# A fused patch-embedding, attention and expert layer on one core: the router's products as strips of columns, its softmax in two parts

## The chip, the core and the metric

The kernel runs on one core of a Trainium2 chip (trn2). The metric is the device time of one execution in microseconds (us). A core has five engines with streams of their own: TensorE (PE, matrix products into PSUM), VectorE (DVE), ScalarE (ACT), GpSimd (POOL) and SyncE (SP, which here only issues DMAs). They order themselves by semaphores. PEld is the loading of weights into PE, which runs beside its products.

## What is computed

32 images of 3x96x96 become 37 tokens of 256 numbers each (36 patches and a class token), to which 128 text tokens are joined: 165 tokens an image, 5280 in all. A layer of attention follows and a layer of eight experts, in which each expert takes the 660 tokens with the highest probability for it. Cut to what matters here:

```python
h = h + attn(layernorm(h))            # 16 heads, causal, every fourth key column masked
z = layernorm(h)
xn = z * rsqrt(mean(z * z) + EPS) * norm_weight
logits = xn @ router_w.T + router_b   # 256 -> 8 experts
probs = softmax(logits, axis=-1)
gates, idx = top_k(probs.T, 660)      # per expert
...                                   # expert layers on xn[idx], scattered back, divided by the sum of gates
```

## The kernel before

The work is written out by hand, one stream for each engine, with a semaphore for each hand-over. There are four stages: the patch embedding, the attention rounds, the search for each expert's 660 tokens, and the experts.

The attention runs in rounds, one for each image b from 0 to 31, written in `round_of(b)` of PE, DVE and the loops of the others. Two images make a pair n = b // 2, and 330 tokens are three tiles of A = 110. A round of PE holds the products of image b + 2 (`queries`, `keys`, `values`, L880, L890, L899), the row scores of image b + 1 (L918, L921), from which DVE takes the row maxima (L1351), the key scores of image b (`key_scores`, L944, four groups), whose exponentials ACT takes (L719) and whose future keys POOL zeroes (`zero_future`, L560), and last the mixing with the values (`mix_values`, L963). The mixing has two halves, `mix_values(b, 0)` and `mix_values(b, 1)`; each puts products of 32 weight columns into four groups of 32 partitions of a PSUM bank. After each half DVE forms the head outputs (`heads_out`: reciprocal L1362, product L1366).

Queries and keys must be packed before the scores: SP copies them to Qp and Kp with nine DMAs a round (`pack`, L375 and L379), and after these in the same queue the row maxima (`pack_max`, L384). `key_scores(b, 0)` waits for the row maxima of its image.

Odd rounds also carry the next-but-one pair's transposes (L870, copied by ACT into `xnT`, L690) and the route of the next pair; even rounds carry the output projection of the pair before (L973) and its residual sum (L1324). `route(n)` (L1012) multiplies the normalised tokens of pair n with G, the router's matrix with the norm weight folded in and centred. For the first two pairs it stands in round 0. For the others it stands in an odd round, between the last key scores and the mixing. The tokens are the weights there and the eight router columns are streamed:

```python
for r in range(RT):                   # 3 tiles of 110 tokens
    for k in range(KD):               # 2 halves of the 256 features
        mm = pe.matmul(bank(at_bank)[0:A, at_col + r * NE:at_col + (r + 1) * NE],
                       xnT[:, n % 2, k, r * A:(r + 1) * A], G[:, k, :], ...)
```

DVE then scales the result by the spread of each token and adds a constant (`router_part`, L1398), ahead of `heads_out`. Later POOL makes logits of it (`logits`, called by `scale2`, L531 and L534), three tiles a pair into L.

When the last round is over, DVE waits for all 16 pairs' logits and does the softmax of all 48 tiles of 8 at once: maximum (L1483), subtraction (L1486), exponential on ACT (L775), sum, reciprocal and product (L1488, L1490, L1493). ACT's exponential stands behind `ln2_apply` of the last pair (L736), which POOL multiplies with the norm weight (L543). PE transposes the probabilities (L1138); DVE splits their bits into a top half (L1497) and a low half (L1498) and makes the keys R of the top half (L1500). The search has ten steps; in each, DVE counts keys below four candidates (L1512) and ACT below three (L788), PE adds up the counts (L1143), and DVE picks a digit (L1527) and the next candidates. The low half is made negative in step 0 (L1516) and used after step 4.

Of the kernel before, what the change touches and what calls it, by code (L numbers as in the profile page):

```python
# [18 lines left out]
D = 256  # L19
# [38 lines left out]
PAIR = 2 * T  # L58
PADC = PAIR + 4
# [69 lines left out]
def build(nc, xT, wl, h0, addrows, clsrows, minus, watt, wpT, vecs, rowv, w1, w2, const_f, const_b, out):  # L129
    ctx = ExitStack()  # L130
    with ctx:
# [36 lines left out]
        G = sb("G", [128, KD, NE])  # L168
# [67 lines left out]
        with ExitStack() as early:  # L236
# [6 lines left out]
            bpe = sb1("bpe", [128, DL])  # L243
            bvB, bpB = sb1("bvB", [128, KD, A]), sb1("bpB", [128, KD, A])
# [87 lines left out]
        def route_place(n):  # L332
            return (2, SCRATCH + n * RT * NE) if n < 2 else (4, 0)
# [119 lines left out]
        def _(pool):  # L453
# [25 lines left out]
            def rstd1(n):  # L479
# [12 lines left out]
                if n >= 3:  # L492
                    pool.wait_ge(u_ready, RT * (n - 2))
                    apart(pool)
# [172 lines left out]
        def _(act):  # L667
# [15 lines left out]
            def copy_xnT(n):  # L683
                for c in range(KD):
                    act.wait_ge(t1_done, 2 * n + c + 1)
                    if c == 0 and n >= 2:
                        act.wait_ge(q_done, 2 * n - 2)
                        act.wait_ge(xnK_ready, 2 * n - 2)
                        act.wait_ge(route_done, n - 1)
                    act.activation(xnT[:, n % 2, c, 0:PAIR], bank(7 - c)[:, 0:PAIR], ACT.Copy).then_inc(xnT_ready, 1)  # L690

# [46 lines left out]

            ln1_apply(0)
# [6 lines left out]
            for b in ROUNDS:  # L746
# [104 lines left out]
        def _(pe):  # L851
# [51 lines left out]
            def row_scores(n, i, free):  # L903
                q = n % 3
                if i == 0:
                    pe.wait_ge(qk_packed[q], 144 * (n // 3 + 1))
                    if n >= 5 and n % 2 == 1:
                        pe.wait_ge(u_ready, RT * (n // 2 + 1))
# [39 lines left out]
            def mix_values(b, c):  # L948
# [5 lines left out]
                if c == 0 and b == 1:  # L954
                    pe.wait_ge(u_ready, RT * 2)
# [48 lines left out]
            def route(n):  # L1004
                pe.wait_ge(router_ready, 2)
                pe.wait_ge(xnT_ready, 2 * n + 2)
                if n >= 2:
                    pe.wait_ge(u_ready, RT * (n - 1))
                at_bank, at_col = route_place(n)
                for r in range(RT):  # L1010
                    for k in range(KD):
                        mm = pe.matmul(bank(at_bank)[0:A, at_col + r * NE:at_col + (r + 1) * NE],  # L1012
                                       xnT[:, n % 2, k, r * A:(r + 1) * A], G[:, k, :],
                                       start=(k == 0), stop=(k == KD - 1))
                mm.then_inc(route_done, 1)

# [54 lines left out]
            def round_of(b):  # L1071
# [64 lines left out]
            pe.wait_ge(probs_ready, 1)  # L1136
# [140 lines left out]
        def _(dve):  # L1277
# [42 lines left out]
            def residual(p, r):  # L1320
                dve.wait_ge(proj_done, RT * p + r + 1)
                dve.wait_ge(bp_added, RT * p + r + 1)
                dve.wait_ge(u_ready, RT * p + r + 1)
# [68 lines left out]

            def router_part(n):
                dve.wait_ge(route_done, n + 1)
                dve.wait_ge(spread_ready, n + 1)
                at_bank, at_col = route_place(n)
                for r in range(RT):
                    dve.scalar_tensor_tensor(U[0:A, n, r, :], bank(at_bank)[0:A, at_col + r * NE:at_col + (r + 1) * NE],  # L1398
                                             spread[0:A, n % 3, r:r + 1], bpe[0:A, D:DL], ALU.mult, ALU.add)\
                       .then_inc(u_ready, 1)  # L1400

            def round_of(b):
# [61 lines left out]
                if u == 1 and n >= 1 and n + 1 < NPAIR:  # L1464
                    router_part(n + 1)
# [16 lines left out]
            dve.wait_ge(logit_ready, NPAIR)  # L1482
            dve.tensor_reduce(SEL[0:A, 0:NT], L[0:A], AX.X, ALU.max).then_inc(sm_chain, 1)  # L1483
            dve.wait_ge(sm_chain, 1)
            top = SEL[0:A, 0:NT].rearrange("p (b o) -> p b o", o=1).to_broadcast([A, NT, NE])
            dve.tensor_tensor(L[0:A], L[0:A], top, ALU.subtract).then_inc(sm_shift, 1)  # L1486
            dve.wait_ge(sm_exp, 1)
            dve.tensor_reduce(SEL[0:A, NT:2 * NT], L[0:A], AX.X, ALU.add).then_inc(sm_chain, 1)  # L1488
            dve.wait_ge(sm_chain, 2)
            dve.reciprocal(SEL[0:A, 2 * NT:3 * NT], SEL[0:A, NT:2 * NT]).then_inc(sm_chain, 1)  # L1490
            dve.wait_ge(sm_chain, 3)
            inv = SEL[0:A, 2 * NT:3 * NT].rearrange("p (s k o) -> p s k o", k=NK, o=1).to_broadcast([A, SEG, NK, NE])
            dve.tensor_tensor(pr_t[0:A, :].rearrange("p (k e s) -> p s k e", k=NK, e=NE),  # L1493
                              L[0:A].rearrange("p (s k) e -> p s k e", k=NK), inv, ALU.mult).then_inc(probs_ready, 1)
# [3 lines left out]
            dve.tensor_scalar(low_half.bitcast(U32), bits, 0x7fff, None, ALU.bitwise_and).then_inc(bits_split, 1)  # L1498
# [9 lines left out]
            def search_step(step, keys):  # L1508
# [5 lines left out]
                if step == 0:  # L1514
                    dve.wait_ge(bits_split, 2)
# [315 lines left out]
```

## Time and profile before

| | us |
|---|---|
| median of 3 runs | 807.24 |
| lowest and highest | 804.72 and 810.0 |
| the profiled execution | 809.98 |
| its span, from the first to the last instruction | 808.2 |
| PE busy in the span | 722.6 |
| DVE busy in the span | 577.4 |
| POOL busy in the span | 399.3 |
| ACT busy in the span | 384.6 |

The profiled execution lies 2.7 us above the median of the runs, and 1.8 us of it lie around the span. Times in the rows count from the start of the span. Engines overlap, so a share of busy time says nothing of what an edit there is worth; the wait that ends last does. PE's products are pipelined: a row's duration of one pass is longer than the distance from one pass to the next. A float32 product shows as two passes in the trace and as one row in the order of the program.

### The profile page before, as it was taken

To read this page: it belongs to the slowest core of one execution; us is meant where nothing else is said; L and a number is where in the kernel's file an instruction comes from. 1 tells how busy PE (TensorE), PEld (TensorE's weight loads), DVE (VectorE), ACT (ScalarE), POOL (GpSimd) and SP (SyncE) were. 2 spreads that over 40 slices of the span, in tenths; PEclk is the share of its full clock that TensorE was granted. 3 is DMA by queue.
4 is the path that set the end of the run, shared out by engine and by line. 5 is a ranking of instruction groups with operands and counts; after the bars stand their busy time and mean duration, and the time that the engine had idled before them with its cause. 6 is when DMAs were issued, how large, how long until landed. Compare 5 with 4: busy or idle time off the path is not lost.

```text
span 808.2 us, 18719 instructions
## 1 busy us (share of the span) xinstructions
PE 722.6 (89%) x6762; PEld 664.5 (82%) x6762; DVE 577.4 (71%) x1383; ACT 384.6 (48%) x826; POOL 399.3 (49%) x582
## 2 busy tenths in 40 slices
PE   6899999999999999999997113599999999999994
PEld 5778889888888988888975013599999999999993
DVE  0355878888878877887875678758778787787451
ACT  0223445545445545545533371163745747466460
POOL 4323455565656656556644360314553736447334
PEclk9998999999999999999999655589999999999998
DMA  9856566687678677568661621103434344333123
GB/s 303 228 98 90 87 100 131 123 122 119 123 116 125 106 104 98 107 107 126 109 96 36 222 94 52 35 12 92 132 56 142 54 133 102 83 95 50 31 24 34
DMA packets 80999, 82.80 MB, mean 102 GB/s; under 512 B 35737, under 2 KB 73863, under 8 KB 80780
## 3 DMA queue, kind: packets, MB, share of 16 engines
q1 hardware_dynamic: 67132, 65.34, 41.0%
q0 software_dynamic: 11840, 11.12, 8.6%
q10 hardware_dynamic: 1936, 5.15, 2.1%
q8 instruction: 54, 0.88, 0.5%
q14 instruction: 37, 0.30, 0.2%
HBM read 35.02 MB, written 16.22 MB: 63 GB/s over the span
## 4 chain that ended last, share of the span: by engine, by line
PE 82%; DVE 5%; issue 5%; DMA 4%; POOL 1%; ACT 1%; SPq 1%; POOLq 0%; DVEq 0%; ACTq 0%
PE ps_all L1212 15%; PE ps_all L1232 14%; PE ps_all L963 10%; PE ps_all L944 7%; PE ps_all L973 5%; PE ps_all L921 5%; PE ps_all L880 5%; PE ps_all L918 3%; PE ps_all L890 3%; PE ps_all L899 3%; DVE r_arena L1512 2%; PE ps_all L1176 2%; PE ps_all L1012 2%; DMA H<-emb 2%; PE ps_all L1246 1%
## 5 line engine op out<-in xcount | busy, mean ns | idle before, releaser
L560 POOL TENSOR_SCALAR_AFFINE_SELECT r_arena<-r_arena 126x660 f32<-126x660 f32 x128 | 98.4, 769 | 153.6 <-ACT r_arena L719 153.6
L653 POOL DMA_INDIRECT out<-r_arena x48 | 83.4, 1737 | 114.6 <-DVE r_arena L1691 102.6
L1351 DVE TENSOR_REDUCE mx<-ps_all 128x4 f32<-128x504 f32 (+1 forms) x160 | 105.4, 670 | 24.6 <-PE ps_all L921 24.1
L719 ACT ACTIVATE r_arena<-ps_all 126x660 f32<-126x660 f32 x128 | 92.3, 721 | 62.8 <-PE ps_all L944 61.5
L1362 DVE RECIPROCAL r_arena<-ps_all 128x165 f32<-128x165 f32 x64 | 76.1, 1189 | 34.0 <-PE ps_all L963 34.0
L1713 DVE TENSOR_TENSOR hT_lo<-r_arena,hT_hi 128x330 fp32r<-128x330 f32 x128 | 63.3, 501 | 40.7 <-ACT r_arena L821 40.7
L640 POOL DMA_INDIRECT xe<-xn_rows,r_arena x48 | 59.9, 1249 | 61.2 <-issue 34.3
L944 PE MATMUL ps_all<-Qp,Kp 98*126 98x166 f32 x512 | 85.3, 290 | 4.9 <-ACT r_arena L719 3.2
L921 PE MATMUL ps_all<-Kp,Qp 96*65 96x56 f32 (+1 forms) x512 | 89.1, 293 | 0.0
L819 ACT ACTIVATE hT_hi<-ps_all,vec_s 128x330 fp32r<-128x330 f32 x128 | 68.8, 538 | 38.0 <-PE ps_all L1212 37.3
L1212 PE MATMUL ps_all<-xeT_hi,W_hi 128*128 128x330 f32 x256 | 83.6, 326 | 1.1 <-DVE xeT_lo L1705 1.1
L1212 PE MATMUL ps_all<-xeT_lo,W_hi 128*128 128x330 f32 x256 | 82.7, 323 | 0.0
L1212 PE MATMUL ps_all<-xeT_hi,W_lo 128*128 128x330 f32 x256 | 82.1, 321 | 0.0
L1232 PE MATMUL ps_all<-hT_hi,W_hi 128*128 128x330 f32 x256 | 81.6, 319 | 0.0
L697 ACT ACTIVATE q_hi<-ps_all,vec_s 128x166 fp32r<-128x166 f32 x64 | 22.1, 396 | 124.0 <-PE ps_all L880 124.0
L1232 PE MATMUL ps_all<-hT_hi,W_lo 128*128 128x330 f32 x256 | 80.6, 315 | 0.0
L1232 PE MATMUL ps_all<-hT_lo,W_hi 128*128 128x330 f32 x256 | 80.4, 314 | 0.0
L944 PEld LDWEIGHTS ps_all<-Qp,Kp 98*126 98x126 f32 x512 | 69.6, 192 | 10.8 <-ACT r_arena L719 6.9
L921 PEld LDWEIGHTS ps_all<-Kp,Qp 96*65 96x65 f32 (+1 forms) x512 | 67.0, 167 | 5.7
L821 ACT ACTIVATE r_arena<-ps_all,vec_s 128x330 f32<-128x330 f32 x128 | 67.9, 530 | 0.0
L963 PE MATMUL ps_all<-r_arena,V 126*32 126x165 f32 x1024 | 63.1, 319 | 0.6 <-DVE H L1398 0.6
L963 PE MATMUL ps_all<-r_arena,cf 126*32 126x165 f32 x1024 | 61.9, 315 | 0.0
(192 smaller groups left out, 1688.5 us busy)
## 6 DMA issues: line engine op xcount, KB each, us to landing
H<-w SPq DMA_DIRECT2D x16, 1024.0 KB, 6.4
Qp<-q_hi SPq DMA_DIRECT2D x64, 166.0 KB, 3.9
Kp<-k_hi SPq DMA_DIRECT2D x128, 63.0 KB, 4.1
Qp<-q_lo SPq DMA_DIRECT2D x32, 166.0 KB, 4.6
out<-H SPq DMA_DIRECT2D x16, 330.0 KB
xn_rows<-r_arena SPq DMA_DIRECT2D x16, 330.0 KB
Kp<-k_lo SPq DMA_DIRECT2D x64, 63.0 KB, 4.1
H<-h SPq DMA_DIRECT2D x11, 346.5 KB, 3.9
```

The source lines that it names most:

```text
L560: pool.affine_select(PT[0:S, g, :, :], PT[0:S, g, :, :], [[0, 4], [STEP - 1, T]], ALU.is_ge, 0.0, base=STEP - 2, channel_multiplier=-STEP) ...
L653: pool.indirect_dma_start(rows_out, bass.IndirectOffsetOnAxis(tok[0:A, e % NTB, a:a + 1], 0), yw[0:A, a, :], None, bounds_check=NTOK - 1, ...
L719: act.activation(PT[0:S, g, :, :].rearrange("p (k h) t -> p k h t", k=2), pair[:, :, :, 0:T], ACT.Exp, scale=float(HD) ** -0.5).then_inc(e ...
L819: act.activation(hT_hi[:, f, j * HALF:(j + 1) * HALF], bank(n % 4)[:, 0:HALF], ACT.Gelu, bias=b1_s[:, e, f:f + 1]).then_inc(gelu_done, 1)
L821: act.activation(h_raw[:, n % 4, :], bank(n % 4)[:, 0:HALF], ACT.Gelu, bias=b1_s[:, e, f:f + 1]).then_inc(gelu_done, 1)
L921: mm = pe.matmul(dst[0:rows, 2 * j * cols:2 * (j + 1) * cols].rearrange("p (w s) -> p w s", w=2), Qp[0:MROW, q, h, at_row:at_row + rows], ...
L944: mm = pe.matmul(dst[0:S, j * TE:(j + 1) * TE], Kp[0:MROW + 2, q, h, g % 2, :], Qp[0:MROW + 2, q, h, :], start=(j == 0), stop=(j == 1), sk ...
L963: mm = pe.matmul(dst, lhs, PT[0:S, 2 * c + w, j, :], start=(w == 0 and part == 0), stop=(w == 1), skip_group_check=True)
L1212: mm = pe.matmul(bank(n % 4)[:, 0:HALF], w[:, k, f * 128:(f + 1) * 128], x[:, k, cols], start=(i == 0), stop=(i == len(terms) - 1))
L1232: mm = pe.matmul(bank(4 + c)[:, 0:HALF], w[:, f, c * 128:(c + 1) * 128], h[:, f, cols], start=(i == 0), stop=(i == len(terms) - 1))
L1351: dve.tensor_reduce(dst, src, AX.X, ALU.max).then_inc(max_ready, 1)
L1362: dve.reciprocal(rS[:, c, :], bank(2 + c)[:, T:2 * T]).then_inc(rs_sum, 1)
```

## The change

From pair 2 on, the route's operands change places: the router's columns, widened with zeros from 8 to 32 (G is now part of `G_all`, whose other columns DVE sets to zero once), are the weights, and 110 tokens are streamed. The three tiles of a pair go to three groups of 32 partitions of bank 4, strip by strip. The result stands with experts in rows; so DVE copies it to SBUF (`copy_route`), PE transposes it back between the halves of the mixing (`turn_route`), and only then DVE does `router_part`, now between the two `heads_out`. The counts of the semaphores that guard bank 4 follow (`route_count`, `turn_count`, `z_count`, `u_count`).

The softmax is done for the first 45 tiles and for the last 3 apart. Maximum and subtraction of the first part stand right after DVE's last full round, its exponential on ACT in the round after, its sum, reciprocal and product after DVE's last round; then the second part follows, whose exponential ACT does ahead of the last `ln2_apply`. The mask that cuts the low half of the bits moves from ahead of R into step 0 of the search, and the product on it from step 0 to step 1.

```diff
+        def route_count(n):
+            return n + 1 if n < 2 else 2 * n - 1
+        def turn_count(n):
+            return 2 * n
+        def z_count(n):
+            return 4 * n - 1
+        def u_count(n, r=RT - 1):
+            return RT * n + r + 1 if n < 2 else z_count(n) + r + 1
...
             def route(n):
...
+                if n >= 2:
+                    for k in range(KD):
+                        for r in range(RT):
+                            mm = pe.matmul(bank(4)[32 * r:32 * r + 32, 0:A], G_all[:, k, :],
+                                           xnT[:, n % 2, k, r * A:(r + 1) * A],
+                                           start=(k == 0), stop=(k == KD - 1), skip_group_check=True)
+                    mm.then_inc(route_done, 1)
+                    return
...
+            def turn_route(n):
+                pe.wait_ge(u_ready, z_count(n))
+                pe.transpose(bank(4)[0:A, 128:128 + 96], zT[:, :], ident[0:96, 0:96]).then_inc(route_done, 1)
...
                     mix_values(b, 0)
+                    if u == 1 and n >= 1 and n + 1 < NPAIR:
+                        turn_route(n + 1)
                     mix_values(b, 1)
...
             def router_rows():
                 dve.wait_ge(vec_in, 16)
+                dve.memset(G_all[:, :, NE:32], 0.0)
...
+            def copy_route(n):
+                dve.wait_ge(route_done, route_count(n))
+                dve.tensor_copy(zT[:, :], bank(4)[0:96, 0:A]).then_inc(u_ready, 1)
...
-                if u == 1 and n >= 1 and n + 1 < NPAIR:
-                    router_part(n + 1)
+                late_route = u == 1 and n >= 1 and n + 1 < NPAIR
+                if late_route:
+                    copy_route(n + 1)
...
                     heads_out(b, 0)
+                if late_route:
+                    router_part(n + 1)
+                if has_s:
                     heads_out(b, 1)
...
+                if b == B:
+                    exp_logits(0)
...
+            exp_logits(1)
             ln2_apply(NPAIR - 1)
-
-            act.wait_ge(sm_shift, 1)
-            act.activation(L[0:A, :, :], L[0:A, :, :], ACT.Exp).then_inc(sm_exp, 1)
...
             for b in ROUNDS:
                 round_of(b)
...
+                if b == B - 1:
+                    shift_logits(0)
+            scale_probs(0)
+            shift_logits(1)
+            scale_probs(1)
...
-            dve.tensor_scalar(low_half.bitcast(U32), bits, 0x7fff, None, ALU.bitwise_and).then_inc(bits_split, 1)
...
                 if step == 0:
+                    dve.tensor_scalar(low_half.bitcast(U32), bits, 0x7fff, None, ALU.bitwise_and).then_inc(bits_split, 1)
+                if step == 1:
                     dve.wait_ge(bits_split, 2)
```

`shift_logits(i)` is the maximum and subtraction of part i, `scale_probs(i)` its sum, reciprocal and product, `exp_logits(i)` its exponential; the operations are those of before.

PE in an odd round, from the last key scores (L944) over the route (L1012) and the mixing (L963) to the next queries (L880), before:

```order
L944 MATMUL ps_all<-Qp,Kp 126x166 x4
L1012 MATMUL ps_all<-G,xnT 110x8 x6
L963 MATMUL ps_all<-r_arena,V 32x165 x4
L963 MATMUL ps_all<-r_arena,cf 32x165 x4
L963 MATMUL ps_all<-r_arena,V 32x165 x4
L963 MATMUL ps_all<-r_arena,cf 32x165 x4
L963 MATMUL ps_all<-r_arena,V 32x165 x4
L963 MATMUL ps_all<-r_arena,cf 32x165 x4
L963 MATMUL ps_all<-r_arena,V 32x165 x4
L963 MATMUL ps_all<-r_arena,cf 32x165 x4
L880 MATMUL ps_all<-xnT,W_s 128x166 x4
```

The same stretch of PE in the changed kernel, where L960 are the key scores, L1028 the strips, L979 the mixing and L1043 the turn:

```order
L960 MATMUL ps_all<-Qp,Kp 126x166 x4
L1028 MATMUL ps_all<-xnT,G 32x110 x6
L979 MATMUL ps_all<-r_arena,V 32x165 x4
L979 MATMUL ps_all<-r_arena,cf 32x165 x4
L979 MATMUL ps_all<-r_arena,V 32x165 x4
L979 MATMUL ps_all<-r_arena,cf 32x165 x4
L1043 MATMUL ps_all<-cf,zT 110x96
L979 MATMUL ps_all<-r_arena,V 32x165 x4
L979 MATMUL ps_all<-r_arena,cf 32x165 x4
L979 MATMUL ps_all<-r_arena,V 32x165 x4
L979 MATMUL ps_all<-r_arena,cf 32x165 x4
L896 MATMUL ps_all<-xnT,W_s 128x166 x4
```

The six products of the route change shape from 110x8 to 32x110, and one product of 110x96 stands new in the middle of the mixing.

DVE in the same odd round, from the statistics of the second norm (L1292, L1299) over the router sums (L1398) and the head outputs (L1362, L1366) to the next row maximum (L1351), before:

```order
L1292 BN_STATS st<-H 110x6 x3
L1299 BN_AGGR mv<-st 110x2 x3
L1398 SCALAR_TENSOR_TENSOR H<-ps_all,spread,bpe 110x8 x3
L1362 RECIPROCAL r_arena<-ps_all 128x165
L1366 TENSOR_TENSOR r_arena<-ps_all,r_arena 128x165
L1362 RECIPROCAL r_arena<-ps_all 128x165
L1366 TENSOR_TENSOR r_arena<-ps_all,r_arena 128x165
L1351 TENSOR_REDUCE mx<-ps_all 128x2x2
```

The same stretch of DVE in the changed kernel, with the copy of the strips (L1426) and the router sums (L1434):

```order
L1322 BN_STATS st<-H 110x6 x3
L1329 BN_AGGR mv<-st 110x2 x3
L1426 COPY zT<-ps_all 96x110
L1392 RECIPROCAL r_arena<-ps_all 128x165
L1396 TENSOR_TENSOR r_arena<-ps_all,r_arena 128x165
L1434 SCALAR_TENSOR_TENSOR H<-ps_all,spread,bpe 110x8 x3
L1392 RECIPROCAL r_arena<-ps_all 128x165
L1396 TENSOR_TENSOR r_arena<-ps_all,r_arena 128x165
L1381 TENSOR_REDUCE mx<-ps_all 128x2x2
```

The copy takes the place of the router sums, and these stand behind the first head output.

DVE from its last residual (L1324) to the first counts of the search (L1512), before:

```order
L1324 TENSOR_TENSOR H<-H,ps_all 110x264 x3
L1292 BN_STATS st<-H 110x6 x3
L1299 BN_AGGR mv<-st 110x2 x3
L1483 TENSOR_REDUCE r_arena<-L 110x48
L1486 TENSOR_TENSOR L<-L,r_arena 110x384
L1488 TENSOR_REDUCE r_arena<-L 110x48
L1490 RECIPROCAL r_arena<-r_arena 110x48
L1493 TENSOR_TENSOR r_arena<-L,r_arena 110x16x24
L1497 TENSOR_SCALAR r_arena<-ps_all 128x330
L1498 TENSOR_SCALAR r_arena<-ps_all 128x330
L1500 TENSOR_SCALAR r_arena<-r_arena 128x330
```

The same place in the changed kernel, up to the reciprocal of the second part (L1440 and L1443 are maximum and subtraction, L1449, L1451 and L1455 sum, reciprocal and product, L1354 the residual):

```order
L1440 TENSOR_REDUCE r_arena<-L 110x45
L1443 TENSOR_TENSOR L<-L,r_arena 110x360
L1354 TENSOR_TENSOR H<-H,ps_all 110x264 x3
L1322 BN_STATS st<-H 110x6 x3
L1329 BN_AGGR mv<-st 110x2 x3
L1449 TENSOR_REDUCE r_arena<-L 110x45
L1451 RECIPROCAL r_arena<-r_arena 110x45
L1455 TENSOR_TENSOR r_arena<-L,r_arena 110x15x24
L1440 TENSOR_REDUCE r_arena<-L 110x3
L1443 TENSOR_TENSOR L<-L,r_arena 110x24
L1449 TENSOR_REDUCE r_arena<-L 110x3
L1451 RECIPROCAL r_arena<-r_arena 110x3
```

Five instructions on 45 tiles stand around the residual and the statistics, and the five on 3 tiles (the last of them is the next row) behind them.

## Rows read from the trace of the kernel before

**Rows 1.** The page, part 4: share of the chain that ended last, by engine

```profile
PE 82%; DVE 5%; issue 5%; DMA 4%; POOL 1%; ACT 1%; SPq 1%; POOLq 0%; DVEq 0%; ACTq 0%
```

**Rows 2.** Busy times by stage: length, then PE, PEld, DVE, ACT, POOL; clock; DMA

```profile
250.00:400.00 150.00, 150.00 (x1751) 134.09 (x1744) 122.31 (x287) 76.31 (x162) 88.36 (x172) 1.00 0.69 110
```

**Rows 3.** Timeline of PE, odd round 19: start, us, operation, [idle before]

```profile
296.31 1.25 PE L1012 MATMUL ps_all<-G,xnT 128*110 128x8 f32 x12
...
297.49 0.49 PE L963 MATMUL ps_all<-r_arena,V 126*32 126x165 f32 x8
...
298.63 0.46 PE L963 MATMUL ps_all<-r_arena,V 126*32 126x165 f32 x8
...
299.47 0.46 PE L963 MATMUL ps_all<-r_arena,cf 126*32 126x165 f32 x8
...
299.87 1.40 PE L880 MATMUL ps_all<-xnT,W_s 128*128 128x166 f32 x8
...
300.98 0.68 PE L944 MATMUL ps_all<-Qp,Kp 98*126 98x166 f32 x4
```

**Rows 4.** Timeline of the other engines in the same stretch

```profile
296.81 0.40 DVE L1299 BATCH_NORM_AGGREGATE mv<-st 110x2 f32<-110x6 f32 x3
...
297.39 0.77 POOL L560 TENSOR_SCALAR_AFFINE_SELECT r_arena<-r_arena 126x660 f32<-126x660 f32 x1 [0.71 <-ACT r_arena L719]
...
297.60 0.49 DVE L1398 SCALAR_TENSOR_TENSOR H<-ps_all,spread,bpe 110x8 f32<-110x8 f32 x3 [0.39 <-PE ps_all L1012]
...
297.69 0.68 SPq L384 DMA_DIRECT2D Qp<-mT  x1
...
298.88 1.20 DVE L1362 RECIPROCAL r_arena<-ps_all 128x165 f32<-128x165 f32 x1 [0.79 <-PE ps_all L963]
...
300.36 1.18 DVE L1362 RECIPROCAL r_arena<-ps_all 128x165 f32<-128x165 f32 x1
...
302.12 0.68 DVE L1351 TENSOR_REDUCE mx<-ps_all 128x4 f32<-128x504 f32 x1 [0.22 <-PE ps_all L921]
```

**Rows 5.** All mixing passes from 170 to 410 us: ns min/median/max of one

```profile
L963 PE MATMUL ps_all<-r_arena,V x640: 303/303/328, 177.7 to 407.4; 126*32 126x165 f32 x160
```

**Rows 6.** Timeline of the same round: a group of transposes, and a copy out of PSUM

```profile
295.38 0.45 PE L870 MATMUL ps_all<-cf,xn 110*128 110x110 f32 x3
...
295.58 0.32 DVE L1357 CAST mT<-ps_all 16x165 fp32r<-16x165 f32 x1 [0.43 <-PE ps_all L929]
```

**Rows 7.** The chain in order of time: transfers of row maxima, issue and us to landing

```profile
53.21 2.12 DMA Qp<-mT
...
417.33 2.96 DMA Qp<-mT
```

**Rows 8.** Timeline from the last residual to the second step of the search

```profile
442.60 0.43 DVE L1324 TENSOR_TENSOR H<-H,ps_all 110x264 f32<-110x264 f32 x1 [1.24 <-PE ps_all L973]
...
448.92 0.55 DVE L1483 TENSOR_REDUCE r_arena<-L 110x48 f32<-110x384 f32 x1 [2.55 <-POOL L L534]
449.07 1.58 ACT L736 ACTIVATE r_arena<-H,shift,rs 110x256 f32<-110x256 f32 x3 [7.28 <-POOL shift L522]
...
449.85 1.91 POOL L543 TENSOR_TENSOR r_arena<-r_arena,row_s 110x256 f32<-110x256 f32 x3 [0.81 <-ACT r_arena L736]
...
450.97 0.19 ACT L776 ACTIVATE warm<-cf 128x1 f32<-128x1 f32 x1
...
451.69 0.46 DVE L1490 RECIPROCAL r_arena<-r_arena 110x48 f32<-110x48 f32 x1
...
452.18 0.80 DVE L1493 TENSOR_TENSOR r_arena<-L,r_arena 110x384 f32<-110x384 f32 x1
...
453.88 0.50 DVE L1497 TENSOR_SCALAR r_arena<-ps_all 128x330 uint32<-128x330 uint32 x1 [0.91 <-PE ps_all L1138]
...
454.71 0.32 DVE L1500 TENSOR_SCALAR r_arena<-r_arena 128x330 f32<-128x330 uint32 x1
...
461.19 0.17 DVE L1527 SCALAR_TENSOR_TENSOR met<-ps_all,cf 128x7 f32<-128x7 f32 x1 [0.61 <-PE ps_all L1143]
```

More of the change, by code:

```diff
@@ L58 @@
 PAIR = 2 * T
+SM = (slice(0, NT - RT), slice(NT - RT, NT))
 PADC = PAIR + 4
@@ L167, in build @@
         spread = sb("spread", [128, 3, RT])
-        G = sb("G", [128, KD, NE])
+        G_all = sb("G", [128, KD, 32])
+        G = G_all[:, :, 0:NE]
         L = sb("L", [128, NT, NE])
@@ L737, in ln2_apply, with exp_logits @@
                                    scale=rs2[0:A, r:r + 1]).then_inc(xc_ready, 1)
+            def exp_logits(i):
+                act.wait_ge(sm_shift, i + 1)
+                act.activation(L[0:A, SM[i], :], L[0:A, SM[i], :], ACT.Exp).then_inc(sm_exp, 1)
             ln1_apply(0)
@@ L1391, in router_constant @@
                 dve.wait_ge(router_ready, 4)
+            def copy_route(n):
+                dve.wait_ge(route_done, route_count(n))
+                dve.tensor_copy(zT[:, :], bank(4)[0:96, 0:A]).then_inc(u_ready, 1)
             def router_part(n):
[L1394 removed]
+                dve.wait_ge(route_done, route_count(n) if n < 2 else turn_count(n))
                 dve.wait_ge(spread_ready, n + 1)
[L1396 removed]
                 for r in range(RT):
[L1398 to L1400 removed]
+                    src = bank(2)[0:A, SCRATCH + (n * RT + r) * NE:SCRATCH + (n * RT + r + 1) * NE] if n < 2 else \
+                        bank(4)[0:A, 128 + 32 * r:128 + 32 * r + NE]
+                    dve.scalar_tensor_tensor(U[0:A, n, r, :], src, spread[0:A, n % 3, r:r + 1], bpe[0:A, D:DL],
+                                             ALU.mult, ALU.add).then_inc(u_ready, 1)
@@ new lines, in shift_logits @@
+            def shift_logits(i):
+                tiles, count = SM[i], SM[i].stop - SM[i].start
+                dve.wait_ge(logit_ready, SM[i].stop // RT)
+                dve.tensor_reduce(SEL[0:A, tiles], L[0:A, tiles], AX.X, ALU.max).then_inc(sm_chain, 1)
+                dve.wait_ge(sm_chain, 3 * i + 1)
+                top = SEL[0:A, tiles].rearrange("p (b o) -> p b o", o=1).to_broadcast([A, count, NE])
+                dve.tensor_tensor(L[0:A, tiles], L[0:A, tiles], top, ALU.subtract).then_inc(sm_shift, 1)
@@ new lines, in scale_probs @@
+            def scale_probs(i):
+                tiles, pairs = SM[i], slice(SM[i].start // NK, SM[i].stop // NK)
+                sums, invs = SEL[0:A, NT:2 * NT], SEL[0:A, 2 * NT:3 * NT]
+                dve.wait_ge(sm_exp, i + 1)
+                dve.tensor_reduce(sums[:, tiles], L[0:A, tiles], AX.X, ALU.add).then_inc(sm_chain, 1)
+                dve.wait_ge(sm_chain, 3 * i + 2)
+                dve.reciprocal(invs[:, tiles], sums[:, tiles]).then_inc(sm_chain, 1)
+                dve.wait_ge(sm_chain, 3 * i + 3)
+                inv = invs[:, tiles].rearrange("p (s k o) -> p s k o", k=NK, o=1)\
+                    .to_broadcast([A, pairs.stop - pairs.start, NK, NE])
+                dve.tensor_tensor(pr_t[0:A, :].rearrange("p (k e s) -> p s k e", k=NK, e=NE)[:, pairs],
+                                  L[0:A, tiles].rearrange("p (s k) e -> p s k e", k=NK), inv, ALU.mult)\
+                   .then_inc(probs_ready, 1)
```

34 lines of the change are left out of this document (10 added, 24 removed).

## The prediction

> **What bounds the kernel now.** I read the chain of waits first. TensorE (PE) holds 82% of it [rows 1], so a saving counts where PE is the engine that is late. The busy times by stage say where that is: from 250 to 400 us PE is busy 150.00 of 150.00 us at a granted clock of 1.00, VectorE (DVE) 122 us, GpSimd (POOL) 88 us, ScalarE (ACT) 76 us [rows 2]. In the attention rounds an edit is worth what it takes off PE's stream, until another wait ends last. I then read one odd round in order of time, PE alone [rows 3] and the others beside it [rows 4]. Between the last round and the search the chain runs over POOL, DVE and ACT in turn, one at a time; there every instruction counts.
>
> **Part 1, the route as strips (14 odd rounds).** Today six products with 8 moving columns load 110 weight columns each: 12 passes from 296.31, and the first mixing pass starts at 297.49, so 1.18 us [rows 3]. Afterwards six products load 32 columns and stream 110, in three column groups. The nearest row is the mixing, which uses four such groups: its first half, 32 passes of 165 columns, takes 297.49 to 298.63, 1.14 us, while a pass lasts 0.303 us [rows 3, 5]; so four run side by side and a group gives a pass every 0.14 us, 0.85 ns per column. A strip pass of 110 columns is then 0.094 us, and each group has two products of two passes: 0.375 us. Going into the groups costs something; I take 0.09, near the price of the way out, which is 0.12: the last batch starts at 299.47, lasts 0.28, and the next full product starts at 299.87 [rows 3]. Mixing then starts at 296.31 + 0.09 + 0.375 = 296.775, 0.71 earlier.
>
> The turn is a transpose between the two halves. No row has it there. The nearest is a group of three transposes of 110 columns, 0.45 from the first start to the last end, at most 0.15 each; I count 0.13 [rows 6]. With a way out of 0.12 and one in of 0.09 it costs 0.34. Bounds: 0.13 if switching were hidden, 0.74 if each switch waited for a whole pass of 0.303 [rows 5]. I take 0.34, since the 0.12 is a switch out of these very products. The second half starts at 296.775 + 1.14 + 0.34 = 298.255 against 298.63: 0.375 earlier.
>
> The Trainium skill, "TensorEngine Tiling (Array Packing)", section Key Properties, says that changing the tiling mode drains TensorE. It speaks against the turn, which adds two changes; by 0.12 each the sum stands, by a full drain it is rival C.
>
> Three waits stand close behind. First, the second half needs the fourth zeroing of POOL, which ends at 297.39 + 0.77 = 298.16 [rows 4]; a few hundredths for the hand-over make 298.2. It is ready just in time and caps the gain at 0.42. Second, the turn needs DVE's copy of 96x110. DVE is free at 296.81 + 0.40 = 297.21 and today idles 0.39 for the route [rows 4]; a copy of 165 columns takes 0.32 [rows 6], so the copy ends by 297.53, before PE asks at 297.9. Third, DVE now does the three router sums (0.49) between the two head outputs instead of ahead of them. The first reciprocal moves from 298.88 to about 298.17, the second comes 1.48 + 0.49 later, at 300.14 instead of 300.36, and the outputs end near 301.7; the next row maximum, which today waits 0.22 for PE and starts at 302.12, is asked for at 301.75 to 301.85 [rows 4]. Queued behind the moved sums are only that output and this maximum, so the cover holds, with under 0.2 to spare.
>
> The wait that I think takes the place of the saved work is a transfer. The row maxima of the next round go to Qp by a DMA that SP issues at 297.69, after the nine packing DMAs of its queue [rows 4], and the next key scores, today at 300.98 [rows 3], need it. SP's time is set by the start of this round, so it does not move. From issue to landing the chain shows 2.12 and 2.96 us [rows 7]; it shows only those that ended a wait, so others may be anywhere that today's gap of 3.29 allows. I take 2.96, which is from the same place of a later round: landing at 300.65, PE released at 300.70, so the key scores gain 0.28, not 0.375. One such round of the 14 already waits on it (417.33) and gains nothing. That is 13 x 0.28 = 3.6 us. With 2.12 it would be 14 x 0.375 = 5.3; with 3.2 or more, next to nothing.
>
> **Part 2, the softmax.** Today: 448.92 (maximum) to 452.18 + 0.80 = 452.98 (probabilities), 4.06 us [rows 8]. ACT's exponential stands behind its normalisation of the last pair (449.07 + 1.58). Afterwards 45 of 48 tiles are done early. Maximum and subtraction of these, some 1.1 us, fall into the 1.24 us that DVE idles before the last residual; sum, reciprocal and product, some 1.8 us, into the 2.55 us that it idles before 448.92 [rows 8]. What is left is 24 columns: five DVE instructions and one exponential. The small rows are 0.17 (7 columns) for DVE and 0.19 (one column) for ACT [rows 8]; I take 0.18 and 0.21, and 0.19 for the five hand-overs: 0.90 + 0.21 + 0.19 = 1.30. Saved: 2.76. Were the small ones as dear as today's 0.46 to 0.80, only about 0.6 would be saved.
>
> The mask of the low bits leaves the path to R: 453.88 to 454.71 becomes 0.50 + 0.04 [rows 8], 0.29 saved. In step 0 it takes the place of the product that moves on, and in step 1 that product (0.52) stands in 0.61 us of idle time ahead of L1527 [rows 8]. Both are hidden; uncovered they cost 0.5. ACT's last normalisation now follows the small exponential, 0.38 later, and POOL's products end 0.38 later, at 452.14. ACT must wait for those before its counts, and R is ready at 455.03 - 3.05 = 451.98; ACT's three counts are shorter than DVE's four, so I price this at nothing, at most 0.2. Part 2 gives 3.05 (bounds 0.6 + 0.29 - 0.2 = 0.7, and 3.1). The search and all behind it, down to the first gather, move with it.
>
> **Part 3.** The zeroing of G stands before the first maxima on DVE, about 0.1 us lost.
>
> **Sum.** 3.6 + 3.05 - 0.1 = 6.55 us off the profiled execution: 809.98 (span 808.2 and 1.8 around it) becomes 803.4. The median of the runs is 807.24, 2.7 below that execution, so the forecast is 800.7.
>
> **The rivals.**
> A, the forecast: 800.7, chance 0.42; its own range is 798.5 to 803.
> B, the transfer lands early enough and PE takes the whole 0.375: 5.3 + 2.95 = 8.2 off, 799.0. For it: the 2.12 row. Against: the 2.96 row, and the nine packings ahead in the queue. Chance 0.24.
> C, the two switches are full drains (the turn 0.74, the second half at 298.66), or the transfer lands 3.2 after issue: the attention part gives nothing, 2.95 are left, 804.3. Against: 0.12 in the row. Chance 0.17.
> D, slower: the strips run one behind the other. Place: PE between the last key scores and the mixing of each odd round. Price: 12 x 0.094 + 0.09 = 1.22 and the turn 0.34, so 1.56 instead of 1.18, +0.38 x 14 = 5.3, less 2.95: 809.6; with full drains too, +8 and 815. It decides from 1.39 us for route and turn together, where 14 x 0.21 eats part 2. Against: mixing passes go four at a time, and each there streams other columns too. Chance 0.06.
> E, the change does not do what it says of the softmax: small instructions cost as much as large ones, or the early part is late for its idle time. Then 3.6 + 0.7 - 0.1 = 4.2 off, 803.0. Chance 0.11.
>
> **How the numbers follow.** The runs spread over 5.3 us, so a median is good to some 2 us, and about 1% (8.1 us) is what a measurement can tell from no change. The low end is B at POOL's cap (14 x 0.42 + 2.95 = 8.8, 798.4) less 2; the high end is C plus 2. Under 799.2 lie about a third of A and half of B, a little of the rest: 0.28. Over 815.3 lies half of D: 0.03.
>
> **What would show it.** Right: in odd rounds, mixing starts about 0.38 after the route's first strip, three strips within hundredths of a microsecond; a single transpose costs near 0.34 from half to half; the copy ends before PE asks; the key scores of the next round wait on SP's row maxima in most rounds; from the last logits to the probabilities 1.3 us. Wrong: strips in turn, a turn over 0.7, the row maximum of DVE starting without waiting for PE, or the probabilities more than 2 us behind the last logits.

## The result, and the profile after

The changed kernel takes 804.85 us (median of 20 runs, 800.13 to 808.36), the kernel before 807.88 (20 runs, 804.41 to 810.33). The medians lie 3.0 us apart; the ratio is 0.996, and its 95% interval, 0.9946 to 0.9975, allows 2.0 to 4.4 us. The forecast was 6.55 less. The direction is right and the time lies inside the stated range, near its high end; the gain is less than half of what was forecast. The profiled execution took 805.36, its span 803.6.

The chain by engine, from the page of the changed kernel, answers to [rows 1]:

```profile
PE 80%; DVE 5%; issue 5%; DMA 4%; SPq 2%; POOL 1%; ACT 1%; POOLq 0%; DVEq 0%
```

SPq, the queue that issues transfers, has gone from 1% to 2% while PE lost two points. That is the first hint. Now the same odd round as in [rows 3], on PE (start, us, operation):

```profile
294.21 0.48 PE L1028 MATMUL ps_all<-xnT,G 128*32 128x110 f32 x9
294.44 0.33 PE L979 MATMUL ps_all<-r_arena,V 126*32 126x165 f32 x1
294.52 0.27 PE L1028 MATMUL ps_all<-xnT,G 128*32 128x110 f32 x3
294.61 0.33 PE L979 MATMUL ps_all<-r_arena,V 126*32 126x165 f32 x4
...
295.45 0.46 PE L979 MATMUL ps_all<-r_arena,cf 126*32 126x165 f32 x7
295.84 0.29 PE L1043 MATMUL ps_all<-cf,zT 96*110 96x96 f32 x1
296.07 0.49 PE L979 MATMUL ps_all<-r_arena,V 126*32 126x165 f32 x8
...
298.44 0.69 PE L960 MATMUL ps_all<-Qp,Kp 98*126 98x166 f32 x4
```

The twelve strip passes come three at a time; from the first to the first full batch of mixing (four passes) it is 0.40, where [rows 3] have 1.18. Counted from the round's first query product (286.07 here, 288.25 before), that batch stands at 8.54 and not 9.25: 0.71 earlier. Eight batches of 0.14 would end the first half at 295.73; the second half starts at 296.07, so the turn costs 0.34. The second half stands at 10.00 and not 10.39.

The other engines in this stretch, against [rows 4]:

```profile
294.95 0.24 DVE L1426 COPY zT<-ps_all 96x110 f32<-96x110 f32 x1
295.98 1.20 DVE L1392 RECIPROCAL r_arena<-ps_all 128x165 f32<-128x165 f32 x1 [0.80 <-PE ps_all L979]
...
297.46 0.48 DVE L1434 SCALAR_TENSOR_TENSOR H<-ps_all,spread,bpe 110x8 f32<-110x8 f32 x3
297.86 1.18 DVE L1392 RECIPROCAL r_arena<-ps_all 128x165 f32<-128x165 f32 x1
...
299.58 0.68 DVE L1381 TENSOR_REDUCE mx<-ps_all 128x4 f32<-128x504 f32 x1 [0.17 <-PE ps_all L937]
...
295.20 0.77 POOL L572 TENSOR_SCALAR_AFFINE_SELECT r_arena<-r_arena 126x660 f32<-126x660 f32 x1 [0.71 <-ACT r_arena L731]
...
295.94 0.68 SPq L396 DMA_DIRECT2D Qp<-mT  x1
```

DVE's copy ends at 295.19, before PE asks (295.84); the next row maximum still waits for PE, 0.17 where it was 0.22. POOL's zeroing ends at 295.97 and the second half starts 0.10 later. All this is as forecast. What follows a round is not. Here are the key scores of the round behind each odd round, in us after the odd round's first query product, worked out from the timelines and the landings of the row maxima:

```
odd round        5     7     9    11    13    15    17    19    21    23    25    27    29
before       12.74 12.74 12.73 12.72 12.89 12.73 12.74 12.74 12.73 12.72 12.74 12.73 12.43
changed      12.37 12.38 12.58 12.57 12.80 12.50 12.66 12.38 12.97 12.60 12.40 12.47 12.51
 maxima land 12.23 12.24 12.53 12.53 12.76 12.45 12.62 12.22 12.93 12.55 12.36 12.42 12.47
```

PE alone would bring 12.37 everywhere (earlier behind round 29, where no query products follow). In ten of the thirteen rounds the key scores start 0.04 after the landing: the transfer ends the wait. What PE waited for ahead of its key scores between 110 and 425 us (us in total, times), for the kernel before and then the changed one:

```profile
  DMA Qp<-mT: 1.8, 2
```

```profile
  DMA Qp<-mT: 5.0, 10
```

And the way from the last logits to step 2 of the search on DVE, against [rows 8]:

```profile
448.23 0.20 DVE L1455 TENSOR_TENSOR r_arena<-L,r_arena 110x24 f32<-110x24 f32 x1
449.33 0.50 DVE L1550 TENSOR_SCALAR r_arena<-ps_all 128x330 uint32<-128x330 uint32 x1 [0.91 <-PE ps_all L1168]
449.87 0.58 DVE L1552 TENSOR_SCALAR r_arena<-r_arena 128x330 f32<-128x330 uint32 x1
450.49 0.55 DVE L1564 TENSOR_SCALAR_CACHE_REDUCE r_arena<-r_arena,cf 128x330 f32<-128x330 f32 x1
...
455.56 0.52 DVE L1570 TENSOR_SCALAR r_arena<-r_arena 128x330 f32<-128x330 uint32 x1
456.00 1.42 DVE L1577 TENSOR_SCALAR cand_base<-cf,cand 128x8 f32<-128x8 f32 x1
...
457.73 0.56 DVE L1564 TENSOR_SCALAR_CACHE_REDUCE r_arena<-r_arena,cand 128x330 f32<-128x330 f32 x1
```

and POOL beside it:

```profile
446.85 0.23 POOL L546 TENSOR_TENSOR L<-L,row_s 110x24 f32<-110x24 f32 x1 [0.18 <-POOL L L543]
...
448.44 1.82 POOL L555 TENSOR_TENSOR r_arena<-r_arena,row_s 110x256 f32<-110x256 f32 x3 [1.21 <-ACT r_arena L748]
...
454.44 1.46 POOL L624 CAST r_arena<-cf 110x384 bf16<-110x384 f32 x1
455.60 1.80 POOL L625 COPY r_arena<-cb 110x384 bf16<-110x384 bf16 x1
```

The kernel before has these rows in its steps 0 and 1, on DVE and on POOL:

```profile
458.02 0.39 DVE L1538 SCALAR_TENSOR_TENSOR cand<-digit,cf 128x8 f32<-128x8 f32 x1
...
460.36 0.22 DVE L1523 TENSOR_SCALAR cand_base<-cf,cand 128x8 f32<-128x8 f32 x1
...
461.40 0.17 DVE L1538 SCALAR_TENSOR_TENSOR cand<-digit,cand_base 128x8 f32<-128x8 f32 x1
```

```profile
455.86 1.46 POOL L612 CAST r_arena<-cf 110x384 bf16<-110x384 f32 x1
457.02 1.79 POOL L613 COPY r_arena<-cb 110x384 bf16<-110x384 bf16 x1
```

From the last logits to the probabilities it is 447.08 to 448.43, 1.35, and was 4.10. But the product that makes R lasts 0.58 and not 0.32, and ends 0.19 after POOL's last product (450.26). An addition of eight columns, L1577, lasts 1.42 and not 0.22, and ends at 457.42, when POOL's copy ends (457.40). Step 1 of the search takes 4.08 (453.65 to 457.73); it took 3.16. Step 0 went from 3.37 to 3.15. From the last logits to step 2 it is 10.65 against 12.71, so 2.06 gained. The kernel before had a sign of this: L1538 lasts 0.39 in step 0, where POOL copies beside it, and 0.17 in step 1, where POOL does not.

### The profile page after: what moved, and what is told of

It reads as the page before. It is cut to its first block, busy times and chain, and to the rows that moved or that the text cites. A ratio compares the mean times of both kernels' runs of the same rounds, so it can differ in the third digit from the quotient of the medians.

```text
span 803.6 us, 18768 instructions
## 1 busy us (share of the span) xinstructions
PE 718.0 (89%) x6776; PEld 652.6 (81%) x6776; DVE 580.4 (72%) x1403; ACT 384.7 (48%) x827; POOL 396.4 (49%) x582
## 4 chain that ended last, share of the span: by engine, by line
PE 80%; DVE 5%; issue 5%; DMA 4%; SPq 2%; POOL 1%; ACT 1%; POOLq 0%; DVEq 0%
PE ps_all L1262 15%; PE ps_all L1242 14%; PE ps_all L979 9%; PE ps_all L960 7%; PE ps_all L989 5%; PE ps_all L937 5%; PE ps_all L896 5%; PE ps_all L906 4%; PE ps_all L934 3%; PE ps_all L915 3%; PE ps_all L1206 2%; DVE r_arena L1564 2%; SPq L391 2%; DMA H<-emb 2%; PE ps_all L1276 1%
## 5 line engine op out<-in xcount | busy, mean ns | idle before, releaser
L665 POOL DMA_INDIRECT out<-r_arena x48 | 81.7, 1702 | 117.4 <-DVE r_arena L1745 105.5
L960 PE MATMUL ps_all<-Qp,Kp 98*126 98x166 f32 x512 | 85.9, 291 | 5.5 <-DMA Qp<-mT 2.7
L960 PEld LDWEIGHTS ps_all<-Qp,Kp 98*126 98x126 f32 x512 | 69.9, 193 | 12.9 <-ACT r_arena L731 6.5
L979 PE MATMUL ps_all<-r_arena,V 126*32 126x165 f32 x1024 | 66.1, 317 | 0.6 <-DVE H L1434 0.6
L979 PE MATMUL ps_all<-r_arena,cf 126*32 126x165 f32 x1024 | 64.8, 313 | 0.0
```

The costliest lines, as they stand in the source:

```text
L665: pool.indirect_dma_start(rows_out, bass.IndirectOffsetOnAxis(tok[0:A, e % NTB, a:a + 1], 0), yw[0:A, a, :], None, bounds_check=NTOK - 1, ...
L960: mm = pe.matmul(dst[0:S, j * TE:(j + 1) * TE], Kp[0:MROW + 2, q, h, g % 2, :], Qp[0:MROW + 2, q, h, :], start=(j == 0), stop=(j == 1), sk ...
L979: mm = pe.matmul(dst, lhs, PT[0:S, 2 * c + w, j, :], start=(w == 0 and part == 0), stop=(w == 1), skip_group_check=True)
```

## The experiments

Two theories on the missing part came out of these rows: the transfer of the row maxima takes most of what PE gained, and POOL's work holds up DVE in the search. The rivals: PE pays more for the strips than priced, the granted clock falls oftener, or the long DVE instructions are long for a reason of their own. Besides the times, each run is read by two lengths: the *stretch*, from the key scores of round 4 to those of round 30 (13 odd rounds; it is left out where a part of it ran at a granted clock of 0.5), and the time from the last logits to step 2.

```
run                  ratio to before [95%]        stretch   logits to step 2
before               1                            310.98    12.71
changed              0.996  [0.9946, 0.9975]      308.83    10.65
route_only           0.9969 [0.9952, 0.9986]      308.65    12.76
softmax_only         0.9975 [0.9956, 0.9993]      -         10.65
pack_sooner          0.9921 [0.9893, 0.9949]      305.37    10.63
copies_early         0.9938 [0.9916, 0.996]       308.89     9.75
both                 0.9913 [0.9886, 0.994]       305.38     9.75
turn_late            0.9911 [0.9882, 0.994]       305.62     9.76
before_pack_sooner   0.9993 [0.9974, 1.0012]      310.06    12.75
mask_back            (profile only)               308.55    10.67
mask_only            (profile only)               -         12.46
```

**One part at a time.** route_only is the changed kernel with the softmax, the mask and its product as they were:

```
-            scale_probs(0)
-            shift_logits(1)
-            scale_probs(1)
...
+            dve.wait_ge(logit_ready, NPAIR)
+            dve.tensor_reduce(SEL[0:A, 0:NT], L[0:A], AX.X, ALU.max).then_inc(sm_chain, 1)
...
+            dve.tensor_scalar(low_half.bitcast(U32), bits, 0x7fff, None, ALU.bitwise_and)...
...
                 if step == 0:
-                    dve.tensor_scalar(low_half.bitcast(U32), bits, 0x7fff, None, ALU.bitwise_and)...
-                if step == 1:
                     dve.wait_ge(bits_split, 2)
...
```

> The changed kernel with the old softmax and the old place of the mask: part 1 alone. My theory (the lost gain sits in two waits: the transfer of the row maxima in the attention rounds, POOL's two copies in step 1 of the search): mixing starts 0.7 earlier in odd rounds, the second half 0.37, but the key scores of the next round keep only about 0.15 of it because the row maxima land then, so about 2.2 us over 14 odd rounds in the rows of attention, and the search as in the kernel before (step 1 takes 3.16, not 4.08). Total 0.997 of the kernel before. Rival (PE pays more for strips and turn than priced): the second half would gain well under 0.37. Rival (the granted clock falls oftener): the rows of rounds at full clock gain as forecast, 0.28, and the loss is in stretches at half clock.

As my theory had it: the stretch is 2.33 shorter than before, the second half stands at 10.00, and the key scores start 0.04 after the landing in 10 of 13 rounds. The rival on PE's price falls, as the second half gains 0.39. So does the rival on the clock: the stretch is all at a granted clock of 1.00, and the mean granted clock of the runs is 0.938 with and without the change.

softmax_only is the kernel before with the new functions shift_logits, scale_probs and exp_logits and the moved mask, and with the old route.

> The kernel before with the new softmax and the new place of the mask: part 2 alone. My theory: from the last logits to the probabilities 1.35 instead of 4.10; the product that makes R starts late or lasts 0.58 instead of 0.32 because POOL's last product is still running; in step 1 of the search the addition of candidate bases takes 1.4 instead of 0.2 because POOL's copy is running, so step 1 takes about 4.1 instead of 3.16. Net 2.0 to 2.1 us off the path, 0.9975 of the kernel before. Rival (the long addition comes of the mask and its product standing nearby, not of POOL): the same numbers here, told apart by the run with the copies moved. Rival (the softmax gives the whole 3.05): step 1 at 3.16.

The lengths came as expected: 1.35 to the probabilities, 0.58 for R's product, 4.09 for step 1. Which instruction is held differs, so the expectation missed there. The product of the low bits was caught this time, and the addition behind it was short:

```profile
458.68 1.73 DVE L1536 TENSOR_SCALAR r_arena<-r_arena 128x330 f32<-128x330 uint32 x1
460.34 0.21 DVE L1543 TENSOR_SCALAR cand_base<-cf,cand 128x8 f32<-128x8 f32 x1
```

```profile
458.65 1.58 POOL L614 COPY r_arena<-cb 110x384 bf16<-110x384 bf16 x1
```

Whichever of the two stands there while the copy runs is held to about its end (460.23), and the step costs the same.

**The transfer.** pack_sooner changes when SP may begin:

```
-                sp.wait_ge(q_ready, n + 1)
+                sp.wait_ge(q_hi_ready, KD * (n + 1))
                 for row, src in enumerate((q_hi, q_hi, q_lo)):
+                    if row == 2:
+                        sp.wait_ge(q_ready, n + 1)
                     sp.dma_start(Qp[32 * row:32 * row + 32, i, :, :]...
```

> The changed kernel, but SP sends the two copies of the high query part as soon as ACT has written it, and waits for the low part only ahead of the third transfer: all nine packings and the row maxima behind them are issued about 1.2 earlier. My theory (the row maxima's transfer is what eats the gain of the route): the row maxima land 0.5 or more before PE asks in odd rounds, the key scores behind an odd round gain 0.37 against the kernel before and not 0.15, so some 2 to 3 us less than the changed kernel: 0.993 to 0.994 of the kernel before. Rival (something else holds the key scores, or transfers merely take longer when issued earlier, landing at the same time): the wait stays at 0.04 us between landing and key scores, 0.996.

The row maxima are now issued 8.67 after the round's start and not 9.45 in most rounds, 0.8 sooner where I expected 1.2 (SP now waits for the low key parts), and land at 10.9 to 11.9. The key scores stand at 12.37 in all of rounds 5 to 27. PE and SP at the end of round 17, in pack_sooner and then in the changed kernel:

```profile
267.81 0.69 SPq L398 DMA_DIRECT2D Qp<-mT  x1
...
270.39 1.40 PE L898 MATMUL ps_all<-xnT,W_s 128*128 128x166 f32 x8
271.50 0.69 PE L962 MATMUL ps_all<-Qp,Kp 98*126 98x166 f32 x4
```

```profile
271.68 0.69 SPq L396 DMA_DIRECT2D Qp<-mT  x1
...
273.46 1.40 PE L896 MATMUL ps_all<-xnT,W_s 128*128 128x166 f32 x8
274.88 0.56 PE L960 MATMUL ps_all<-Qp,Kp 98*126 98x166 f32 x3
```

From the query products to the key scores it is 1.11 here and 1.42 there; no row names a wait in the first. The wait for the maxima is nearly gone from the whole stretch:

```profile
  DMA Qp<-mT: 0.3, 1
```

The stretch is 3.46 shorter than the changed kernel's. How much of that belongs to the change is shown by the same edit on the kernel before:

> The kernel before with the sooner packing alone. My theory: there the row maxima were late in only two of the rounds (by 0.17 and, in the round without a packing ahead of it, up to 1.2), so the sooner packing is worth about 1 to 1.4 us, 0.998 to 0.999, against some 3.4 us on the changed kernel: the wait is one that the change made. Rival (sooner packing is as good on its own, and has nothing to do with the route): 0.996 here too.

There it shortens the stretch by 0.92, and the time can't be told from no change. With the transfer out of the way on both sides, the route as strips gives 310.06 - 305.37 = 4.69 in 13 rounds, 0.36 a round: that is PE's whole gain. With the transfer as it was, 2.15 is left. The wait is one that the change made.

**POOL and DVE.** copies_early moves three lines of POOL ahead of its waits:

```
+            pool.memset(tok_w[0:A, 1, 0:1], 0.0).then_inc(warm_set, 1)
+            vals = VAL[0:A, :, :].rearrange("p c v -> p v c")
+            pool.tensor_copy(vals[:, 0], ...).then_inc(vals_ready, 1)
+            pool.tensor_copy(vals[:, 1], ...).then_inc(vals_ready, 1)
             for u in range(2):
                 pool.wait_ge(xn_stored[u], 16 * (NPAIR // 2))
...
-            pool.memset(tok_w[0:A, 1, 0:1], 0.0).then_inc(warm_set, 1)
...
```

> The changed kernel with POOL's memset and two copies of slot values ahead of its wait for the stored rows, so that they run in step 0 of the search, where DVE has no addition of candidate bases. My theory (POOL's copy holds up DVE's addition): the addition takes 0.22 instead of 1.42, step 1 takes 3.16 instead of 4.08, 0.9 us less than the changed kernel: 0.995 of the kernel before. Rival (the addition is long because it stands right behind the product of the low bits): it stays at 1.4 with the copies gone.

DVE in step 1, and POOL's copies, which now begin just ahead of step 0 (446.55 to 449.70) and lie in it:

```profile
451.61 0.33 DVE L1570 TENSOR_SCALAR r_arena<-r_arena 128x330 f32<-128x330 uint32 x1
451.86 0.22 DVE L1577 TENSOR_SCALAR cand_base<-cf,cand 128x8 f32<-128x8 f32 x1
```

```profile
446.26 1.57 POOL L620 CAST r_arena<-cf 110x384 bf16<-110x384 f32 x1
447.53 1.57 POOL L621 COPY r_arena<-cb 110x384 bf16<-110x384 bf16 x1
```

Step 1 takes 3.16 and the way to step 2 is 0.90 shorter, though the product of the low bits stands ahead of the addition as before: the rival falls. The median moved by more than that (ratio 0.9938), but its interval holds the expected 0.995.

Two kernels are about the product that makes R. mask_back puts the mask ahead of it in the changed kernel, mask_only makes the mask edit alone on the kernel before.

```
             dve.tensor_scalar(top_half.bitcast(U32), bits, 15, None, ALU.logical_shift_right)...
+            dve.tensor_scalar(low_half.bitcast(U32), bits, 0x7fff, None, ALU.bitwise_and)...
...
-                if step == 0:
-                    dve.tensor_scalar(low_half.bitcast(U32), bits, 0x7fff, None, ALU.bitwise_and)...
                 if step == 1:
...
```

> The changed kernel with the mask of the low bits back ahead of the product that makes R. My theory (the product is held up by POOL's last product of the final normalisation, which is why moving the mask away gave 0.03 and not 0.29): with the mask ahead of it the product starts 0.4 later, after POOL is through, and lasts 0.32 again; R is ready about 0.15 later than in the changed kernel, measured from the probabilities, 2.15 to 2.2 against 2.02. Rival (the product is long because it follows the shift directly): it lasts 0.32, but R is ready where the kernel before had it, 2.05, or it stays at 0.58.

R came 2.06 after the probabilities; the changed kernel has 2.02. The product lasts 0.32 again, but my 2.15 missed, and 2.05 is what the rival had named. This run shows that the mask's old place costs 0.04 there, and leaves the reason open. The other one settles it:

> The kernel before with the mask and its product at their new places, and nothing else: the old softmax ends later, so POOL's last product of the normalisation is over by then, and POOL's two copies run in step 0 of the search. My theory (both stalls of the changed kernel come from POOL working at that moment): the product that makes R follows the shift directly and yet lasts 0.32, R is ready 1.76 after the probabilities instead of 2.05, and the addition of step 1 takes 0.22, step 1 3.16; the mask edit alone gives what was forecast, 0.29, and 0.2 more in step 0. Rival (the product is long when it follows the shift directly, the addition when it follows the product of the low bits): 0.58 and 1.4 here too.

```profile
454.16 0.50 DVE L1497 TENSOR_SCALAR r_arena<-ps_all 128x330 uint32<-128x330 uint32 x1 [0.90 <-PE ps_all L1138]
454.70 0.33 DVE L1499 TENSOR_SCALAR r_arena<-r_arena 128x330 f32<-128x330 uint32 x1
...
458.03 0.40 DVE L1539 SCALAR_TENSOR_TENSOR cand<-digit,cf 128x8 f32<-128x8 f32 x1
...
460.38 0.33 DVE L1517 TENSOR_SCALAR r_arena<-r_arena 128x330 f32<-128x330 uint32 x1
460.62 0.23 DVE L1524 TENSOR_SCALAR cand_base<-cf,cand 128x8 f32<-128x8 f32 x1
```

POOL's products ended at 452.03 here, and the product behind the shift lasts 0.33: R is ready 1.77 after the probabilities, 0.28 sooner than before. It is POOL that holds it in the changed kernel. Step 1 takes 3.15. Step 0 stayed at 3.39, where I had expected 0.2 less: L1539, with two inputs in SBUF, lasts 0.40 instead of 0.17 while POOL copies (457.27 to 458.85). So the 0.2 that the changed kernel gains in step 0 is the copies' moving out of it, not the mask's moving in.

**Both mends, and the place of the turn.**

> The changed kernel with the sooner packing and the earlier slot copies together. My theory (two separate waits, each of which took part of the forecast gain): the rows show the sum, key scores 12.37 after the round's queries in every odd round and step 1 of the search at 3.16; 3.4 and 0.9 us less than the changed kernel, 0.990 to 0.992 of the kernel before. Rival (one of the two was the clock's doing, or the runs' spread): no better than the better of the two alone.

Rows as expected, stretch 305.38 and 9.75 to step 2. The time alone does not tell it from pack_sooner; the intervals overlap. With 0.9913 it is some 7 us faster than the kernel before, and faster than the changed one. turn_late is this kernel with the turn behind the second half of the mixing:

```
                     mix_values(b, 0)
-                    if u == 1 and n >= 1 and n + 1 < NPAIR:
-                        turn_route(n + 1)
                     mix_values(b, 1)
+                    if u == 1 and n >= 1 and n + 1 < NPAIR:
+                        turn_route(n + 1)
```

> As the run with both mends, but the turn stands behind the second mixing half instead of between the halves, so that there is no way out of and back into the column groups for it alone. If the second half waits for POOL's fourth zeroing, as the forecast has it (ready just in time, a cap of 0.42), the second half starts where it did, 10.00 after the round's queries and 0.10 behind the zeroing, and the turn comes on top behind it: the next round 0.1 to 0.15 later in each odd round, 1.4 to 2 us slower than the run with both mends. Rival (the turn and its two switches set that start): the second half starts at about 9.66 and each odd round is 0.2 shorter, 3 us faster.

```profile
294.35 0.46 PE L981 MATMUL ps_all<-r_arena,cf 126*32 126x165 f32 x7
294.93 0.49 PE L981 MATMUL ps_all<-r_arena,V 126*32 126x165 f32 x8
...
296.19 0.29 PE L1045 MATMUL ps_all<-cf,zT 96*110 96x96 f32 x1
296.32 1.32 PE L898 MATMUL ps_all<-xnT,W_s 128*128 128x166 f32 x8
```

```profile
294.11 0.77 POOL L574 TENSOR_SCALAR_AFFINE_SELECT r_arena<-r_arena 126x660 f32<-126x660 f32 x1 [0.71 <-ACT r_arena L733]
```

With nothing between the halves the second could start 0.28 (two batches) after 294.35, at 294.63. It starts at 294.93, 0.05 after POOL's zeroing (294.88), as it does in all 14 rounds, and stands at 9.96, only 0.04 ahead of where it did: the cap is real, and all but 0.04 of the turn lies in its shadow. Behind the second half the turn takes 0.13, as PE leaves the column groups there anyway. So the next key scores move by 0.02 and not by my 0.1 to 0.15, and the time is the same.

## Why the prediction was right and where it was wrong

Two terms of the sum failed: the transfer, which left 3.6 in the forecast and about 2.3 in the rows, and part 2, 3.05 in the forecast and 2.06 in the rows, because POOL's work holds up DVE. In order:

- *Route as strips, 0.71 earlier:* 0.71. The four-at-a-time row of the mixing priced three-at-a-time strips rightly.
- *Turn, 0.34:* 0.34. All but 0.04 of it lies behind POOL's zeroing, so this price mattered little. The Trainium skill, "TensorEngine Tiling (Array Packing)", section Key Properties, has a change of tiling mode drain TensorE. The rows agree that it costs: 0.23 from the last batch to the turn and 0.23 to the next batch, where batches follow each other in 0.14. It is far from the whole pass of 0.303 at each change that rival C was priced with.
- *POOL's cap of 0.42, DVE's copy, order and cover:* as worked out; turn_late shows the cap.
- *The transfer, 2.96 after an issue that does not move, 0.28 a round, 3.6 in all:* the right wait, the wrong size. The stretch shows 2.15 in 13 rounds, 0.165 a round, so about 2.3 for 14 (2.09 to 2.43 in the stretches of the four kernels with the route and the old packing). The issue, which the forecast held fixed, lies between 9.41 and 10.82 after the round's start, the transfer takes 2.1 to 3.15, and the landing lies between 12.22 and 12.93. One row of the chain stood for all of them. The chain holds only the transfers that ended a wait; the landings of all fourteen rounds were what to read, with their spread.
- *Softmax, 2.76:* 2.75. ACT's counts, priced at nothing, start at 450.55, 0.06 behind DVE's.
- *Mask off the path, 0.29:* 0.03. The step priced DVE alone. The softmax edit brings R's product forward into POOL's last normalisation, which the forecast had placed for ACT's sake and not for DVE's.
- *Product of the low bits hidden in step 1, at most 0.5:* step 1 lost 0.92 and step 0 gained 0.22. The idle time was there, and the 0.52 that the forecast priced is 0.33 where POOL does not work beside it (mask_only). What was missed is that POOL's copies, which depend on stored rows and not on the search, move less than the search does (454.38 for 455.80, 1.42, where step 0 moves by 4.58) and so fall from step 0 into step 1.

Part 2 thus gave 2.06 and not 3.05. With some 2.3 for part 1 and the zeroing of G at 0.1, which no run priced by itself, the rows add up to 4.3 of the 6.55 forecast. The runs say 3.0, 2.0 to 4.4; the two parts alone add up to 0.0056, 4.5 us. At one mean granted clock, 0.938, seven runs of the kernel before have a median of 808.33 and eight of the changed one 805.02, 3.3 apart, so a difference in clock does not hide the rest. Whether anything lies between 3.0 and 4.3 other than the spread of the runs stays open.

That 804.85 lies next to rival C's 804.3 is chance: the turn cost 0.34 and not 0.74, and the transfers left 2.15 in the stretch where C left nothing. It is in part chance, too, that the kernel with both mends reaches about the time that was forecast for the change: the sooner packing gives 0.92 of it without the route.

## What to carry to other kernels

Before a saving on the busiest engine is multiplied by its rounds, list how late every other input of its next instruction arrives in each round, not in the one that the chain shows; a gap of 0.3 us behind a queue of nine transfers is a limit and not a reserve. When one engine's work moves in time, look at what the engine that shares memory with it does at the new time, also where neither waits for the other. And look for the cheap mend: here a wait on a signal that already existed brought the row maxima 0.8 us ahead in most rounds.

## What the hardware showed that was not expected

While POOL copied, cast or multiplied, some DVE instructions took longer and others did not. Held were instructions with one tensor input that read and write SBUF (L1552, 0.58 for 0.32; L1570, 0.52 for 0.33; L1577, 1.42 for 0.22; L1536, 1.73 for 0.33) and one with two SBUF inputs (L1539, 0.40 for 0.17). Not held were the counts with an accumulated sum (L1564, 0.55 beside the cast at 454.61 as at 450.49) and what reads PSUM. The Trainium skill, "SBUF — State Buffer", section "SBUF: two separate sides", says that DVE and GpSimd share one pair of ports as an exclusive lock, kept for a whole instruction, and that the DVE instructions in a two-port mode or with two SBUF inputs need it. The rows agree in part: L1577, L1536 and L1552 end 0.02, 0.18 and 0.19 after the POOL instruction beside them, but L1539 ends at 458.43, inside a copy that lasts to 458.85 by its row. Why that one is let go sooner, and whether the others run in such a mode, no run here shows.

The mixing need not wait for all strips. The strips use three of the four column groups, and the first mixing pass of the fourth starts at 294.44, 0.17 ahead of the other three.

The time of issue alone does not set how long the row maxima travel. Issued 8.67 after the round's start in pack_sooner they took 2.2 to 2.5 to land, at 9.41 to 9.47 in the changed kernel 2.8 to 3.15; but at 9.40 in pack_sooner (round 23), and at 10.66 and 10.82 in the changed kernel, they took 2.1. What stands in their way no run tells.
